# Two graph-transformer layers: mean or division, norm and router's logits in one stage of five-tile groups; the zeroing of the experts' rows beside the queries and the token mixing

**Profiler page.** One profiled execution on the slowest core, in us unless ns is written; L12 is line 12 of the kernel. 1 busy time (PEld: TensorE's weight loads), 2 busy tenths in 40 slices (PEclk: granted clock), 3 DMA queues, 4 the chain that ended last, 5 costly groups with the idle time before them and its releaser, 6 DMA issues. The chain is left out here.

```text
span 5177.8 us, 87312 instructions
## 1 busy us (share of the span) xinstructions
PE 3571.2 (69%) x14952; PEld 2231.9 (43%) x14955; DVE 3378.3 (65%) x9271; ACT 1719.6 (33%) x5377; POOL 2901.1 (56%) x2436
## 2 busy tenths in 40 slices
PE   0587677667899999662784895666666664329993
PEld 0344322222677777552562564333333332316662
DVE  4666576676999999664446556777777777315555
ACT  1344344343232223110002452666666652101110
POOL 1666588688788888404331224777777771442220
PEclk9899887788999999865557997888888885559996
DMA  8567677676666676752224102444444442421215
GB/s 287 101 122 129 108 118 114 99 118 99 109 102 102 104 105 104 175 157 86 84 89 135 58 27 79 118 118 119 118 118 120 118 116 70 155 98 61 64 62 169
DMA packets 419073, 574.25 MB, mean 111 GB/s; under 512 B 63941, under 2 KB 354076, under 8 KB 416533
## 3 DMA queue, kind: packets, MB, share of 16 engines
q0 software_dynamic: 185920, 285.92, 31.2%
q1 hardware_dynamic: 224350, 254.40, 16.2%
q10 hardware_dynamic: 8716, 33.03, 1.6%
HBM read 317.74 MB, written 256.22 MB: 111 GB/s over the span
## 5 line engine op out<-in xcount | busy, mean ns | idle before, releaser
L355 POOL DMA_INDIRECT agg<-rows,idx x880 | 1522.8, 1731 | 436.2 <-ACT rows L333 206.3
L2687 POOL DMA_INDIRECT ring<-projected,ix x880 | 859.1, 976 | 335.2 <-issue 241.1
L2976 PE MATMUL pa<-weighted,one_hot 128*128 128x264 f32 x1760 | 696.6, 512 | 293.4 <-DVE weighted L2814 280.4
L368 PE MATMUL pr<-XN,mt 128*128 x1760 | 660.1, 464 | 21.0 <-ACT mt L339 0.5
L2976 PEld LDWEIGHTS pa<-weighted,one_hot 128*128 128x128 f32 x1760 | 340.7, 230 | 560.3 <-DVE weighted L2814 269.7
L339 ACT ACTIVATE mt<-pm 128x128 f32<-128x128 f32 x880 | 241.8, 275 | 755.5 <-PE pm L377 745.3
L1848 POOL DMA_INDIRECT expert_out<-yo,row_i x190 | 183.4, 965 | 551.6 <-DVE row_i L1897 496.8
L333 ACT ACTIVATE rows<-pr 128x260 f32<-128x260 f32 x880 | 340.6, 387 | 301.1 <-PE pr L368 268.4
L2814 DVE TENSOR_TENSOR weighted<-ring,step_weight 128x264 f32<-128x264 f32 x880 | 364.3, 419 | 79.2 <-issue 76.0
L2823 DVE TENSOR_TENSOR XN<-pa,XN 128x264 f32 x880 | 376.5, 428 | 40.8 <-DVE XN L2823 30.0
L1111 PE MATMUL py<-z,WS 128*128 128x256 f32 x1700 | 399.6, 379 | 0.8 <-DVE z L1016 0.8
(11 more groups left out here) (389 smaller groups left out, 6115.7 us busy)
## 6 DMA issues: line engine op xcount, KB each, us to landing
src_rows<-srows SPq DMA_DIRECT2D x110, 512.0 KB, 5.0
agg<-WS ACTq DMA_DIRECT2D x16, 1625.0 KB, 27.4
agg_in<-agg SPq DMA_DIRECT2D x40, 650.0 KB, 7.1
xi<-expert_in SPq DMA_DIRECT2D x190, 128.5 KB, 2.1
expert_in<-zeros SPq DMA_DIRECT2D x47, 514.0 KB, 15.9
y_in<-expert_out SPq DMA_DIRECT2D x30, 640.0 KB, 5.7
agg<-rows,idx POOLq DMA_INDIRECT x880
ring<-projected,ix POOLq DMA_INDIRECT x880, 2.8
```

The source lines that it names most:

```text
L355: pool.indirect_dma_start(out=self.g.agg[a][:, :], out_offset=bass.IndirectOffsetOnAxis(ap=self.IDX[:, h, j:j + 1], axis=0), in_=self.R[:, ...
L368: pe.matmul(self.pr[:, j % 2, 0:GW], self.MT[:, j % 4, :], cut(self.g.XN, at * GW, [1, GW]), start=True, stop=True).then_inc(self.s_r, 1)
L2687: pool.indirect_dma_start(out=RG[:, b, j, :], out_offset=None, in_=flat(g.xp, 0, [XW, NP], [1, XW]), in_offset=bass.IndirectOffsetOnAxis(a ...
L2976: pe.matmul(pa[:, j % 4, 0:AW], OH[:, j % 4, :], PR[:, j % 4, :], start=True, stop=True).then_inc(s_pa, 1)
```

**Old kernel.**

| | before |
|---|---|
| time, median of 3 | 5175.35 us (5174.88 to 5175.37) |
| profiled execution | 5179.58 us, span 5177.8 us |
| mean granted TensorE clock | 0.819 |
| busy share TensorE, VectorE, ScalarE, GpSimd | 69%, 65%, 33%, 56% |
| layer 0: first sum of the accumulators | 2158.2 us |
| layer 0: last logits | 2363.5 us |
| layer 1: first instruction of the division | 4319.7 us |
| layer 1: last logits | 4447.5 us |

**Task.**

```python
def layer(x, gnn, mix, ffn):
    xn = layernorm(x)
    x = x + gnn(xn) + mix(xn)          # sum over edges; token mixing over all nodes
    return x + ffn(layernorm(x))       # router picks experts for every node
# layer 0: gnn = xn @ W1.T + b1 + (sum of xn[neighbours] / max(count, 1)) @ W2.T + b2
#          ffn = one of 32 experts, hidden 64, by argmax(xn @ router_w.T + router_b)
# layer 1: gnn = attention over edges: sum(exp(e - m) * proj[src]) / (sum(exp(e - m)) + 1e-16), 8 heads
#          ffn = two of 8 experts, hidden 512, weighted by softmax(xn @ gate_w + gate_b)
```

**Change tried.**

`front_phase` takes the place of `mean0_phase`, `attend1_phase`, `norms_phase` and the first part of `route_phase` in both layers. It works by groups of five tiles: in step m the mean (or division) of group m, the sum into X and the statistics of group m-1, root, scales, normed rows and logits of group m-2. The normed rows come from ScalarE (before from VectorE, copied by GpSimd), and all its loops are written out. `choose_phase` holds what is left of `route_phase`. The experts' rows are zeroed by 25 transfers from ScalarE's queue in the loop of layer 0's queries and 25 in the first loop of layer 1's token mixing, each row from one row of zeros; before they were 20 and 27 transfers of up to four rows per partition at the time of the router. In layer 1's attention, memsets of 122 columns become 130, and 32 one-column copies of indices become two copies of 16 columns.

```diff
+XE = D + 1
+TRASH = 2 * P
...
+def clear_rows(engine, g, i, steps):
+    engine.dma_start(flat(g.xe, i * (steps * P * XE), [steps * XE, P], [XE, steps], [1, XE]),
+                     cut(g.zrow, 0, [0, steps], [1, XE])).then_inc(g.s_zero, 16)
...
             @block.scalar
             def _(act):
                 with act.Fori(0, T // 2) as i:
+                    clear_rows(act, g, i, 4)
                     graph.scalar_steps(act, i + FIRST, 0, U)
...
-def mean0_phase(nc, g, w):
...
-def attend1_phase(nc, g):
...
-def norms_phase(nc, g):
...
-def route_phase(nc, g, w, layer, cfg, fw):
...
+def front_phase(nc, g, w, layer, cfg):
...
+        G = 5
+        GROUPS = T // G
...
+                def mean0(m):
+                    v = m % 2
+                    dve.wait_ge(s_l[v], 16 * AGGS * (m // 2 + 1))
+                    dve.tensor_tensor(out=A2[:, :, :], in0=AG[:, v, 0:2, :], in1=AG[:, v, 2:4, :],
+                                      op=ALU.add).then_inc(s_a, 1)
+                    dve.wait_ge(s_a, m + 1)
+                    dve.tensor_tensor(out=A1[:, v, :], in0=A2[:, 0, :], in1=A2[:, 1, :], op=ALU.add).then_inc(s_b, 1)
+                    dve.wait_ge(s_b, m + 1)
+                    dve.tensor_scalar(out=CN[:, v, :], in0=cut(A1, v * G * GW + D, [GW, G]), scalar1=1.0,
+                                      scalar2=None, op0=ALU.max).then_inc(s_cnt, 1)
+                    dve.wait_ge(s_cnt, m + 1)
+                    dve.reciprocal(RC[:, v, :], CN[:, v, :]).then_inc(s_rec, 1)
+                    dve.wait_ge(s_rec, m + 1)
+                    if m >= 2:
+                        dve.wait_ge(s_tp, (m - 1) * G)
+                    dve.tensor_tensor(out=cut(MN, v * G * D, [D, G], [1, D]), in0=cut(A1, v * G * GW, [GW, G], [1, D]),
+                                      in1=cut(RC, v * G, [1, G], [0, D]), op=ALU.mult).then_inc(s_mn, 1)
+
+                def mean1(m):
+                    if m >= 2:
+                        dve.wait_ge(s_add, m - 1)
+                    dve.tensor_tensor(out=cut(MN, m % 2 * G * D, [HD, G * H], [1, HD]),
+                                      in0=cut(g.XN, m * G * AW, [HW1, G * H], [1, HD]),
+                                      in1=cut(CN, m * G * H, [1, G * H], [0, HD]), op=ALU.mult).then_inc(s_mn, 1)
+
+                def add(m):
+                    if layer:
+                        dve.wait_ge(s_mn, m + 1)
+                        more = MN[:, m % 2, :]
+                    else:
+                        dve.wait_ge(s_mm, (m + 1) * G)
+                        more = pm[:, 0:G * D]
+                    x = cut(g.X, m * G * D, [1, G * D])
+                    dve.tensor_tensor(out=x, in0=more, in1=x, op=ALU.add).then_inc(s_add, 1)
+
+                def stats(m):
+                    dve.wait_ge(s_add, m + 1)
+                    for t in tiles(m):
+                        last = dve.bn_stats(out=ST[:, t % G, :], in_=g.X[:, t, :])
+                    last.then_inc(s_st, 1)
+                    dve.wait_ge(s_st, m + 1)
+                    for t in tiles(m):
+                        last = dve.bn_aggr(out=cut(g.mv, 2 * t, [1, 2]), in_=ST[:, t % G, :])
+                    last.then_inc(s_mv, 1)
+
+                def scales(m):
+                    a = m * G
+                    dve.wait_ge(s_sd, m + 1)
+                    dve.reciprocal(cut(g.mv, 2 * a + 1, [2, G]), SD[:, a:a + G]).then_inc(s_rs, 1)
+                    dve.wait_ge(s_rs, m + 1)
+                    dve.scalar_tensor_tensor(out=NB[:, a:a + G], in0=cut(g.mv, 2 * a, [2, G]), scalar=-1.0,
+                                             in1=cut(g.mv, 2 * a + 1, [2, G]), op0=ALU.mult, op1=ALU.mult).then_inc(s_nb, 1)
+
+                def logits(m):
+                    dve.wait_ge(s_lp, (m + 1) * G)
+                    dve.tensor_tensor(out=cut(g.LG, m * G * NE, [NE, G], [1, NE]), in0=cut(pl, 0, [NE, G], [1, NE]),
+                                      in1=cut(BR, 0, [0, G], [1, NE]), op=ALU.add).then_inc(s_lg, 1)
+
+                dve.wait_ge(s_w, NW)
+                for m in range(GROUPS + 3):
+                    if tiles(m - 2):
+                        scales(m - 2)
+                    if tiles(m):
+                        (mean1 if layer else mean0)(m)
+                    if tiles(m - 3):
+                        logits(m - 3)
+                    if tiles(m - 1):
+                        add(m - 1)
+                        stats(m - 1)
+
+            @block.scalar
+            def _(act):
+                for m in range(GROUPS + 2):
+                    if tiles(m - 2):
+                        a = (m - 2) * G
+                        act.wait_ge(s_mv, m - 1)
+                        act.activation(SD[:, a:a + G], cut(g.mv, 2 * a + 1, [2, G]), ACT.Sqrt, bias=g.eps[:, 0:1]
+                                       ).then_inc(s_sd, 1)
+                    if not layer:
+                        for n in tiles(m):
+                            act.wait_ge(s_tp, n + 1)
+                            if n >= 2:
+                                act.wait_ge(s_mm, n - 1)
+                            act.activation(MT[:, n % 2, :], pt[:, n % 2, 0:D], ACT.Copy).then_inc(s_mt, 1)
+                    if tiles(m - 2):
+                        act.wait_ge(s_nb, m - 1)
+                    for n in tiles(m - 2):
+                        act.activation(cut(g.XN, n * RW, [1, D]), g.X[:, n, :], ACT.Identity, bias=NB[:, n:n + 1],
+                                       scale=cut(g.mv, 2 * n + 1, [1, 1])).then_inc(s_xn, 1)
+                    for n in tiles(m - 2):
+                        act.wait_ge(s_xtp, n + 1)
+                        if n >= 2:
+                            act.wait_ge(s_lp, n - 1)
+                        act.activation(XT[:, n % 2, :], px[:, n % 2, 0:D], ACT.Copy).then_inc(s_xt, 1)
+
+            @block.tensor
+            def _(pe):
+                pe.wait_ge(s_w, NW)
+
+                def mean_turned(n):
+                    pe.wait_ge(s_mn, n // G + 1)
+                    if n >= 2:
+                        pe.wait_ge(s_mt, n - 1)
+                    for c in (0, 1):
+                        at = n % G * D + c * P
+                        last = pe.transpose(pt[:, n % 2, c * P:(c + 1) * P], MN[:, n // G % 2, at:at + P], g.ident[:, :])
+                    last.then_inc(s_tp, 1)
+
+                def mean_product(n):
+                    at = n % G * D
+                    pe.wait_ge(s_mt, n + 1)
+                    if n >= G:
+                        pe.wait_ge(s_add, n // G)
+                    for c in (0, 1):
+                        last = pe.matmul(pm[:, at:at + D], MT[:, n % 2, c * P:(c + 1) * P], W2[:, c, :],
+                                         start=c == 0, stop=c == 1)
+                    last.then_inc(s_mm, 1)
+
+                def turned(n):
+                    pe.wait_ge(s_xn, n + 1)
+                    if n >= 2:
+                        pe.wait_ge(s_xt, n - 1)
+                    for c in (0, 1):
+                        last = pe.transpose(px[:, n % 2, c * P:(c + 1) * P], cut(g.XN, n * RW + c * P, [1, P]),
+                                            g.ident[:, :])
+                    last.then_inc(s_xtp, 1)
+
+                def routed(n):
+                    at = n % G * NE
+                    pe.wait_ge(s_xt, n + 1)
+                    if n >= G:
+                        pe.wait_ge(s_lg, n // G)
+                    for c in (0, 1):
+                        last = pe.matmul(pl[:, at:at + NE], XT[:, n % 2, c * P:(c + 1) * P], WR[:, c, :],
+                                         start=c == 0, stop=c == 1)
+                    last.then_inc(s_lp, 1)
+
+                for m in range(GROUPS + 2):
+                    if not layer:
+                        for n in tiles(m):
+                            mean_turned(n)
+                            if n % G:
+                                mean_product(n - 1)
+                        if tiles(m):
+                            mean_product(m * G + G - 1)
+                    for n in tiles(m - 2):
+                        turned(n)
+                        if n % G:
+                            routed(n - 1)
+                    if tiles(m - 2):
+                        routed((m - 2) * G + G - 1)
...
+def choose_phase(nc, g, w, layer, cfg, fw):
...
             @block.sync
             def _(sp):
-                sp.dma_start(WR[:, :, :], router_w.rearrange("(c p) o -> p c o", p=P)).then_inc(s_w, 16)
-                sp.dma_start(BR[:, :], router_b.partition_broadcast(P)).then_inc(s_w, 16)
                 expert_weights(sp, g, w, layer, cfg, fw)
-                sp.wait_ge(s_z, 1)
-                for k in range(0, cfg.steps, 4):
-                    m = min(4, cfg.steps - k)
-                    sp.dma_start(flat(g.xe, k * P * XE, [m * XE, P], [1, m * XE]), g.zeros[:, 0:m * XE]).then_inc(g.s_zero, 16)
...
-                pool.wait_ge(g.s_zero, 16 * -(-STEPS_E // 4))
```

(129 more changed lines are left out.)

108 lines of the change are left out of this document (4 added, 104 removed).

**Outcome.** Run time went up by 0.79%.

| | before | after |
|---|---|---|
| time, median | 5175.11 us (5169.07 to 5175.37, 4 runs) | 5215.67 us (5206.57 to 5220.07, 4 runs) |
| profiled execution, span | 5177.8 us | 5204.3 us |
| mean granted TensorE clock | 0.819 | 0.809 |
| busy share TensorE, VectorE, ScalarE, GpSimd | 69%, 65%, 33%, 56% | 69%, 64%, 34%, 55% |
| layer 0: first sum of the accumulators | 2158.2 us | 2194.7 us |

The ratio is 1.0079, 95% interval 1.0061 to 1.0096: the changed kernel is slower by 0.8%, some 41 us. The prediction was 5181 us with a range of 5152 to 5206.

A forecast was written before the change was run, and what follows sets the result against it. The stages between graph sum and expert choice were taken to run one after another on different engines, TensorE mostly at its lower clock. The terms 5175 - 25 + 29 + 3 gave 5182; predicted 5181 us, range 5152 to 5206.

The forecast's parts named there:

- beside the queries the zeroing costs nothing: Layer 0's queries: issuing the zeroing transfers from ScalarE's stream there was claimed to add nothing to the time.
- layer 0 loses 29 us, because VectorE waits for ScalarE's root before it starts the next mean: Layer 0's fused mean, norm and router: period 23.5 us, eight periods plus 46 us make 234 us against 205, 29 lost.
- layer 1 wins 25 us: Layer 1's fused division, norm and router: ten groups at about 8.9 us plus filling and boundary, 103 us against 128.
- beside the token mixing 3 us: Layer 1's token mixing: 25 zeroing issues on ScalarE at 0.1 us each, some 3 us added.

**Why the forecast was wrong.**

**The main cause.** The changed kernel is slower by 0.8% (5215.67 us against 5175.11) for two reasons, both outside the fused stages. The 25 transfers of zeros beside layer 0's queries hold up the scatters there (queries 797.8 to 829.4 us), and VectorE's attention loop, moved by 23 instructions in its engine's program, has instructions brought in anew in every round (attention 1162.4 to 1192.1 us). With both undone, that is the experts' rows zeroed beside mean, norm and logits again, and 23 memsets fewer so that VectorE's attention loop starts 23 instructions earlier, the fused kernel takes 5150.68 us and is faster than the kernel before by 0.5% (ratio 0.9952, interval 0.9935 to 0.9968). The fused stages win 4.6 us in layer 0 and 38.1 us in layer 1; the two costs turn this into a loss. The loss's size is not steady: the same changed kernel measured once more took 5248.94 us, 70 us above the kernel before on that chip.

**Step "beside the queries the zeroing costs nothing": wrong, and the largest miss.** The forecast priced an issue of ScalarE and found room for it. The transfer has a price too. The DMA engines were already well used there (share 0.69 over the queries of the kernel before), since GpSimd's accumulating scatters move 128x260 f32 each through them, and by the kernel's semaphores the scatters to one accumulator go one after another. With 25 transfers of 514 KB among them GpSimd stands idle before its scatters for 152.5 us instead of 117.8, at the same busy time, ScalarE waits for GpSimd 94.9 us instead of 8.0, and the queries take 829.4 us where they took 797.8, that is 31.6 / 25 = 1.3 us for each transfer. With the transfers moved away and all else kept the queries took 799.3 us; with the same transfers issued by SyncE, so that ScalarE did not issue one, 835.1. So the cost is that of the transfers and not of the issue. That they take their toll by sharing the DMA engines with the scatters is the likeliest reading and was not shown by itself: the share rose from 0.69 to 0.72 only, and of GpSimd's idle time the part that ended with a landed scatter was 52.8 to 74.8 us in four executions, smallest in the slowest of them. The size varies from one execution to the next: 829, 847 and 855 us with ScalarE as the issuer, 1.3 to 2.3 us for each transfer.

**The attention: no term for it, and the second largest miss.** The forecast took two lines of the diff in it (wider memsets, two copies in place of 32) as setup ahead of the loop and looked no further. The stretch grew from 1162.4 to 1192.1 us. It runs a loop of 363 instructions on VectorE and 296 on ScalarE, 18 times. What changed is where these loops lie in their engines' programs, by the unrolling of the new stage and the count of memsets, and in the trace that shows as transfers of the instruction queue: 12 in the attention before, 174 after, ten of 8 KB in each round. At the head of a round VectorE stands still 4.40 us with nothing to wait for, TensorE 6.08 us behind it, and then TensorE has the lower clock (0.50) for some 15 us. The loss is smaller than the stalls: VectorE's stand before this instruction grew from 76.0 to 122.0 us over the attention, 46 us, and the stretch by 29.7 us, that is 1.7 us for each of 18 rounds. The Trainium skill, "Runtime: NRT & Kernel Launch", section "Instruction fetch mechanics", says that most engines hold 512 instructions in two blocks of 256, 16 KiB each, refilled in order, and that a taken branch to a block not held must be fetched before execution goes on. By that, a loop of 363 instructions stays inside or not depending on how it lies on the blocks; this trace agrees in that the same loop body fetches in one kernel and not in the other. Its transfers are of 8 KB each and not of 16, and here the measurement holds. An estimate by that page, with blocks counted from the start of the program as written, fits VectorE only: its loop would lie on two blocks from instruction 2447 and on three from 2470, but ScalarE's on two from 1904 as from 2106, and yet transfers come with ScalarE's stalls in the changed kernel.

That this is a cause by itself was shown in the kernel before: 132 memsets in place of 109 over the same elements, nothing else, brought 97 transfers in place of 12 and a kernel of 5196.35 us against 5179.53, ratio 1.0036 (1.0024 to 1.0049). The reverse in the changed kernel, 79 memsets in place of 102, halved the transfers to 89 and brought the attention back to 1165.1 us, though its time of 5221.56 us did not show it, as its queries took 854.6 us. Where the zeroing was moved away in both, 79 memsets in place of 102 took the kernel from 7.5 us above the kernel before to 28.0 us below it. The transfers left with 79 memsets come with stalls of ScalarE (40.1 us of its standing at the loop's head in 900 us) and cost the attention 2.7 us in one run and nothing in the other (1162.3 us). With VectorE's alone it grew by 13.6 us, with both by 29.7 to 41.6: they do not add up, and why was not settled. Nor was the boundary at which the fetching sets in, as the built program has more instructions than are written.

**Step "layer 0 loses 29 us, because VectorE waits for ScalarE's root before it starts the next mean": the chain is right, its price wrong.** VectorE does wait 8.9 to 9.9 us in each group. But the period is 20.2 us and not 23.5, a value taken between 20 us at full clock and 25.5 at half. TensorE returns to full speed within each period: its granted clock is 0.50 at the start of a group (four matmul instructions in 2.05 us) and 1.00 some 6 us later (eight in 1.89 us). Eight periods of 20.2 us on the mean and 39.3 us of filling and draining make 200.8 us, where 234 were forecast, of them 46 of filling and draining, and the stages took 205.4 before: 4.6 us won instead of 29 lost.

**Step "layer 1 wins 25 us": right in kind, too small.** Up to the last logits the stage takes 89.7 us where it took 127.8, 38.1 us won. The period of a group is 7.84 us, forecast 8.9, as two lines of the changed kernel's timeline show (start, length, engine, line, what, idle time before):

```profile
4401.80 0.19 DVE L1434 RECIPROCAL mean_dev<-sd 128x5 f32<-128x5 f32 x1 [2.40 <-ACT sd L1462]
4409.64 0.19 DVE L1434 RECIPROCAL mean_dev<-sd 128x5 f32<-128x5 f32 x1 [2.30 <-ACT sd L1462]
```

**Step "beside the token mixing 3 us": the size is right, the reason is not borne out.** The forecast gave 0.1 us to each of 25 issues of ScalarE. The mixing grew by 2.5 us, from 248.7 to 251.2, and with its zeroing moved away it still took 251.5 and 251.6 us. What makes the difference stays open.

**The sum.** The forecast added 5175 - 25 + 29 + 3. It was 34 us too high for layer 0 and some 13 us too high for layer 1; with these two put right and the two costs still left out it would have come to about 5135. The kernel with both costs undone took 5150.68 us, some 15 us more. Of these, 3.6 us are the chip, on which the kernel before took 5178.67 us; where the rest goes was not found, so some of what the stages win does not reach the kernel's time. The fused stages were priced 47 us too dear and the two costs, 61 us in the profile, were left out. These misses partly covered each other, so that 5181 us lies as near as 0.7% to 5215.67 is luck.

**What to carry to other kernels.**

Where a transfer is moved to a place in which "nobody waits for that engine", look at the DMA share of that place and at what scatters or gathers wait for one another: here the transfers cost time whoever issued them, while beside mean, norm and logits, with no chained scatters, the same zeros cost nothing that could be measured. Unrolling a stage, or any change of the number of instructions, moves every later loop of that engine; compare the row of the instruction queue of the two profiles over each later loop, as here it went from nothing to ten transfers per round while the busy times of VectorE, ScalarE and GpSimd hardly changed. Such a loop can be shifted back by changing the number of instructions ahead of it, here with memsets of another width.

**What the hardware showed that was not expected.**

- 23 instructions of setup, run once, changed a stretch of 1162 us by 13.6 us in one kernel and 27 us in another (1192.1 to 1165.1), with VectorE's loop itself untouched.
- A stall of 4.4 us on VectorE stands beside one of 6.1 us on TensorE and is followed by three windows of 5 us at clock 0.50, where the kernel before has one and then 0.83. The attention's mean clock went from 0.81 to 0.77, but it was 0.77 also in a run whose attention was back at 1165.1 us.
- 25 transfers of 514 KB of zeros cost the queries 31.6 us in one execution and 49.5 in another of the same kernel (847.3 against 797.8 us). Beside the mean and the norm they cost nothing outside the spread (263.2 and 261.0 us with them, 260.4 to 262.6 without).
- TensorE regained full clock inside a period of 20 us that has a standstill of 5.8 us in it (four matmul instructions in 2.05 us at clock 0.50, later eight in 1.89 at 1.00).
